# Attention with routed keys on one core: where and in which layout eight lists of kept tokens are made

### What is the reference?

```
x = hidden_states                      # (1, 2048, 128), 16 heads of 8 numbers
h = layernorm(x) * (1 + ca) + sa
q, k, v = split(h @ qkv_w.T + qkv_b)   # (1, 16, 2048, 8) each
score = sigmoid(sigmoid(relu(h @ r_w1.T + r_b1) @ r_w2.T + r_b2))   # one per token and head
keep  = the int(2048 * 0.4) = 819 tokens of the highest score, for each head
w     = softmax(where(keep, q @ k.T / sqrt(8), -1e30))
x     = x + ga * (w @ v)
h     = layernorm(x) * (1 + cb) + sb
x     = x + gb * (squared-relu MLP of the one expert, of 8, that the router names for each token)
```

### What was edited?

All eight lists are made ahead of the loop, and everything that made lists 5 to 7 inside it goes, on all four engines. Three buffers of columns (B1) are used in turn in place of five. The columns, the keys' codes and the constants beside them are laid out with the tile number innermost; codes and token numbers become 16-bit constants (code16, token16), filled by GpSimd. The weights of a list matmul are thereby read at `B1[:, i % 3, :, t]`, one number in every 16. On TensorE `row_to_partition` of a list now comes behind the `index_mm` of the next one, and VectorE's `index` one list later. The load of the experts' weights waits for all eight lists.

```diff
--- before.py
+++ after.py
@@ -55,9 +55,6 @@
 TURN_AFTER = 7
 
 ODD_AFTER, ODD_TURN_AFTER = 7, 9
-
-AHEAD = 5
-LIST_BESIDE = {NQ * (i - 3) + 3: i for i in range(AHEAD, NP)}
 
 
 def slot_of(s):
@@ -226,15 +223,16 @@
         offsets = sb("offsets", [P, 4])
         need = sb("need", [P, 2])
         lo_of = sb("lo_of", [P, H, NT], FP16)
-        key_of = sb("key_of", [P, NP, NT, 2], FP16)
+        key_of = sb("key_of", [P, H, NT], FP16)
         place16 = sb("place16", [P, ROWS, NT], FP16)
         ABUF = sb("ABUF", [P, 2112])
         A1 = ABUF[:, 0:1024].bitcast(FP16).rearrange("p (b e q t) -> p b e q t", b=2, e=2, q=ROWS)
-        B0 = WE.rearrange("p n c -> p (n c)")[:, 0:AHEAD * NT * CODES].bitcast(FP16)\
-            .rearrange("p (i t e c) -> p i t e c", i=AHEAD, t=NT, e=2)
+        B0 = WE.rearrange("p n c -> p (n c)")[:, 0:2 * NT * CODES].bitcast(FP16)\
+            .rearrange("p (b e c t) -> p b e c t", b=2, e=2, t=NT)
+        code16 = sb("code16", [P, CODES, NT], FP16)
+        token16 = sb("token16", [P, NT], FP16)
         by_code = sb("by_code", [2 * CODES, 2, 2 * ROWS])
-        rows16 = sb("rows16", [P, STEPS])
-        B1 = sb("B1", [P, AHEAD, NT, 2, CODES], FP16)
+        B1 = sb("B1", [P, 3, 2 * CODES, NT], FP16)
         idx = sb("idx", [P, NP, STEPS], I32)
         G = sb("G", [P, 2, STEPS, 2 * D])
         KR = sb("KR", [P, 2, 2, STEPS, D])
@@ -315,10 +313,6 @@
 
         def tokens_of(i):
 
-            if i >= AHEAD:
-                n = NQ * (i - 3) + 3
-                return (ST[0:2 * CODES, (KSTEPS * n + 3) % 2, 832:832 + 2 * ROWS],
-                        ST[:, (KSTEPS * (n + 1) + 3) % 2, 896:896 + STEPS])
             return SC[0:2 * CODES, [0, 2][i % 2], 0:2 * ROWS], [OP[:, 0:STEPS], ST[:, 0, 0:STEPS]][i % 2]
 
         def turned_m(n):
@@ -405,9 +399,6 @@
         kv_done = sem("kv_done")
         q_done = sem("q_done")
         idx_mm = sem("idx_mm")
-        columns_late = sem("columns_late")
-        rows_copied = sem("rows_copied")
-        row_sum = sem("row_sum")
         row_mm = sem("row_mm")
         code_copied = sem("code_copied")
         ktr_odd = sem("ktr_odd")
@@ -507,7 +498,7 @@
             load_q(0)
             load_q(1)
             m_rows(0)
-            sp.wait_ge(columns_ready, AHEAD)
+            sp.wait_ge(columns_ready, NP)
             for n, w_part in enumerate((w_fc, w_proj)):
                 sp.dma_start(WE[:, :, HD * n:HD * (n + 1)], w_part.rearrange("n p c -> p n c"))\
                     .then_inc(we_in, 16)
@@ -567,6 +558,11 @@
             nc.gpsimd.tensor_copy(place16[:, :, :], cc("place").rearrange("p (q a) -> p q a", a=1)
                                   .to_broadcast([P, ROWS, NT])).then_inc(place_ready, 1)
             pool.wait_ge(place_ready, 1)
+            nc.gpsimd.tensor_copy(code16[:, :, :], cc("code").rearrange("p (c a) -> p c a", a=1)
+                                  .to_broadcast([P, CODES, NT])).then_inc(place_ready, 1)
+            pool.wait_ge(place_ready, 2)
+            nc.gpsimd.tensor_copy(token16[:, :], token).then_inc(place_ready, 1)
+            pool.wait_ge(place_ready, 3)
             for to, name in ((lane16, "lane"), (number16, "number"), (tile16, "block")):
                 nc.gpsimd.tensor_copy(to[:, :], cc(name)).then_inc(pool_step, 1)
                 pool.wait_ge(pool_step, next_step())
@@ -648,42 +644,8 @@
             gathers(1)
             prep(1)
             prep_v(1)
-            def columns(i):
-
-                done = 3 * (i - AHEAD)
-                pool.wait_ge(idx_mm, i - AHEAD + 1)
-                pool.wait_ge(v_ready, i - 1)
-                by_code_of = B1[:, i % AHEAD].rearrange("p t e c -> p (t e) c")
-                by_tile = B1[:, i % AHEAD].rearrange("p t e c -> p t (e c)")
-                shape = [P, NT * 2, CODES]
-                nc.gpsimd.tensor_tensor(by_code_of, key_of[:, i, :, :].rearrange("p t (e a) -> p (t e) a", a=1)
-                                        .to_broadcast(shape),
-                                        cc("code").rearrange("p (h c) -> p h c", h=1).to_broadcast(shape),
-                                        ALU.subtract).then_inc(columns_late, 1)
-                pool.wait_ge(columns_late, done + 1)
-                nc.gpsimd.tensor_scalar(by_code_of, by_code_of, 0.0, None, ALU.is_equal).then_inc(columns_late, 1)
-                pool.wait_ge(columns_late, done + 2)
-                nc.gpsimd.tensor_tensor(by_tile, by_tile, token.rearrange("p (t c) -> p t c", c=1)
-                                        .to_broadcast([P, NT, 2 * CODES]), ALU.mult).then_inc(columns_late, 1)
-
-            def index(i):
-                pool.wait_ge(rows_copied, i - AHEAD + 1)
-                pool.wait_ge(v_ready, i)
-                if i + 1 < NP:
-                    pool.wait_ge(columns_late, 3 * (i + 1 - AHEAD + 1))
-                nc.gpsimd.tensor_tensor(rows16[:, :], rows16[:, :], row_add[:, STEPS * i:STEPS * (i + 1)], ALU.add)\
-                    .then_inc(row_sum, 1)
-                pool.wait_ge(row_sum, i - AHEAD + 1)
-                nc.gpsimd.tensor_copy(idx[:, i, :], rows16[:, :]).then_inc(idx_ready, 1)
 
             for i in range(2, NP):
-                if AHEAD <= i + 1 < NP:
-                    columns(i + 1)
-                if i >= AHEAD:
-                    index(i)
-                    pool.wait_ge(idx_ready, i + 1)
-                elif i + 1 >= AHEAD:
-                    pool.wait_ge(columns_late, 3)
                 if i >= 3:
                     weighted(i - 3)
                 gathers(i)
@@ -770,13 +732,7 @@
                     act.wait_ge(row_mm, i - 1)
                 nc.scalar.activation(by_code[:, i % 2, :], tokens_of(i)[0], ACT.Copy).then_inc(code_copied, 1)
 
-            def copy_rows(i):
-                act.wait_ge(row_mm, i + 1)
-                if i > AHEAD:
-                    act.wait_ge(idx_ready, i)
-                nc.scalar.activation(rows16[:, :], tokens_of(i)[1], ACT.Copy, scale=float(H)).then_inc(rows_copied, 1)
-
-            for i in range(AHEAD):
+            for i in range(NP):
                 copy_codes(i)
 
             act.wait_ge(ktr_odd, 1)
@@ -844,10 +800,6 @@
                     copy_mt(n + 1)
                 if n >= 1:
                     copy_ot(n - 1)
-                if n in LIST_BESIDE:
-                    copy_codes(LIST_BESIDE[n])
-                if n - 1 in LIST_BESIDE:
-                    copy_rows(LIST_BESIDE[n - 1])
                 weights(n, 4, 3)
                 weights(n, 5, 4)
                 weights(n, 6, 4)
@@ -1030,20 +982,20 @@
             dve.wait_ge(dve_step, next_step())
             v.tensor_copy(lo_of[:, :, :].rearrange("p h t -> p t h"), lo_int[:, :].rearrange("p (t h) -> p t h", h=H))\
                 .then_inc(places_ready, 1)
-            v.tensor_copy(key_of[:, :, :, :].rearrange("p i t e -> p t i e"),
-                          key_int[:, :].rearrange("p (t i e) -> p t i e", i=NP, e=2))\
+            v.tensor_copy(key_of[:, :, :].rearrange("p h t -> p t h"), key_int[:, :].rearrange("p (t h) -> p t h", h=H))\
                 .then_inc(places_ready, 1)
 
             def columns(i):
 
-                shape = [P, NT * 2, CODES]
-                v.tensor_tensor(B0[:, i].rearrange("p t e c -> p (t e) c"),
-                                key_of[:, i, :, :].rearrange("p t (e a) -> p (t e) a", a=1).to_broadcast(shape),
-                                cc("code").rearrange("p (h c) -> p h c", h=1).to_broadcast(shape),
+                shape = [P, 2, CODES, NT]
+                v.tensor_tensor(B0[:, i % 2], key_of[:, 2 * i:2 * i + 2, :].rearrange("p e (c t) -> p e c t", c=1).to_broadcast(shape),
+                                code16[:, :, :].rearrange("p c (a t) -> p a c t", a=1).to_broadcast(shape),
                                 ALU.is_equal).then_inc(column_step, 1)
                 dve.wait_ge(column_step, i + 1)
-                v.tensor_tensor(B1[:, i].rearrange("p t e c -> p t (e c)"), B0[:, i].rearrange("p t e c -> p t (e c)"),
-                                token.rearrange("p (t c) -> p t c", c=1).to_broadcast([P, NT, 2 * CODES]),
+                if i >= 3:
+                    dve.wait_ge(idx_mm, i - 2)
+                v.tensor_tensor(B1[:, i % 3], B0[:, i % 2].rearrange("p e c t -> p (e c) t"),
+                                token16[:, :].rearrange("p (c t) -> p c t", c=1).to_broadcast([P, 2 * CODES, NT]),
                                 ALU.mult).then_inc(columns_ready, 1)
 
             def onehot(i):
@@ -1060,13 +1012,16 @@
                                        row_add[:, STEPS * i:STEPS * (i + 1)], ALU.mult, ALU.add).then_inc(idx_ready, 1)
 
             dve.wait_ge(places_ready, 2)
-            dve.wait_ge(place_ready, 1)
-            for i in range(AHEAD):
+            dve.wait_ge(place_ready, 3)
+            for i in range(NP):
                 columns(i)
                 onehot(i)
-                if i >= 1:
-                    index(i - 1)
```

(38 more changed lines are left out.)

### What does the profiler show before the change?

How to read it: one execution, slowest core, us unless ns; L and a number is a source line. 1 busy time by engine, 2 the same in 40 slices (tenths; PEclk the granted TensorE clock), 3 DMA queues, 4 the chain that set the end, 5 groups by cost and what they waited for, 6 DMA issues and landing times.

```text
span 504.7 us, 9687 instructions
## 1 busy us (share of the span) xinstructions
PE 435.4 (86%) x3332; PEld 189.4 (38%) x3335; DVE 399.1 (79%) x1081; ACT 312.3 (62%) x486; POOL 221.4 (44%) x304
## 2 busy tenths in 40 slices
PE   3676558989999999999999999999999998599882
PEld 3342442223333332333323233333332325289772
DVE  8788958868988888789769958888889996846551
ACT  2525200367877878578668747787877874067662
POOL 3300287573405367358427625435000610177775
PEclk9978555599999999899969969999999999899997
DMA  8032600630100100010010000001000032021210
GB/s 255 1 122 67 165 10 6 225 119 5 35 2 7 35 4 5 5 36 2 6 35 3 7 19 19 5 6 36 1 2 2 2 90 79 2 85 54 64 31 23
DMA packets 20209, 21.15 MB, mean 42 GB/s; under 512 B 5740, under 2 KB 15792, under 8 KB 20160
## 3 DMA queue, kind: packets, MB, share of 16 engines
q1 hardware_dynamic: 14689, 16.13, 10.4%
q0 software_dynamic: 5168, 4.00, 3.7%
q10 hardware_dynamic: 303, 0.40, 0.2%
HBM read 14.42 MB, written 7.27 MB: 43 GB/s over the span
## 4 chain that ended last, share of the span: by engine, by line
PE 65%; DVE 19%; issue 6%; DMA 4%; ACT 3%; POOL 2%; POOLq 0%; SPq 0%; DVEq 0%; ACTq 0%
PE OP L1585 18%; PE ST L1569 13%; DVE tile_max L1107 8%; PE SC L1517 6%; PE SC L1515 5%; PE ST L1738 3%; PE SC L1727 3%; PE ST L1542 2%; PE OP L1593 2%; DMA KV<-rows_dram,owner 2%; DVE PR L977 2%; PE ST L1548 2%; DMA QS<-MT 1%; PE ST L1469 1%; PE ST L1534 1%
## 5 line engine op out<-in xcount | busy, mean ns | idle before, releaser
L1107 DVE TENSOR_REDUCE tile_max<-SC 128x1 f32<-128x410 f32 (+1 forms) x512 | 268.4, 575 | 47.7 <-PE SC L1515 44.1
L823 ACT ACTIVATE PR<-ST 128x1024 f32<-128x1024 f32 (+1 forms) x224 | 210.7, 960 | 52.3 <-PE ST L1569 52.2
L586 POOL DMA_INDIRECT G<-kv_dram,idx x104 | 106.7, 1026 | 142.2 <-ACT PR L823 80.7
L1569 PE MATMUL ST<-QS,KT 51*128 51x512 bf16 (+1 forms) x416 | 116.6, 399 | 1.9 <-DMA QS<-MT 1.5
L1585 PE MATMUL OP<-PR,VS 128*32 128x512 f32 x768 | 107.6, 633 | 0.1
L1515 PE MATMUL SC<-KT,QS 48*128 48x410 bf16 x256 | 79.6, 365 | 3.7 <-ACT KT L794 1.9
L1569 PEld LDWEIGHTS ST<-QS,KT 51*128 51x128 bf16 (+1 forms) x416 | 31.7, 96 | 55.7 <-issue 41.1
L1517 PE MATMUL SC<-KT,QS 48*128 48x409 bf16 x128 | 47.0, 367 | 3.4 <-DVE tile_max L1107 0.2
L1519 PE MATMUL SC<-KT,QS 48*128 48x358 bf16 x128 | 43.5, 340 | 0.7 <-DVE tile_max L1107 0.7
L712 POOL DMA_INDIRECT KV<-rows_dram,owner x23 | 24.2, 1051 | 40.8 <-DVE owner L1351 34.1
L1515 PEld LDWEIGHTS SC<-KT,QS 48*128 48x128 bf16 x256 | 19.4, 95 | 45.8 <-DVE tile_max L1107 30.2
(11 more groups left out here) (269 smaller groups left out, 568.0 us busy)
## 6 DMA issues: line engine op xcount, KB each, us to landing
kv_dram<-KV SPq DMA_DIRECT2D x4, 512.0 KB, 2.9
WE<-in_w_fc SPq DMA_DIRECT2D x1, 2048.0 KB, 9.5
WE<-in_w_proj SPq DMA_DIRECT2D x1, 2048.0 KB, 14.8
G<-kv_dram,idx POOLq DMA_INDIRECT x104, 2.3
q_parts_dram<-QP SPq DMA_DIRECT2D x3, 512.0 KB, 3.7
QS<-q_parts_dram SPq DMA_DIRECT2D x16, 96.0 KB
X<-in_x SPq DMA_DIRECT2D x4, 256.0 KB, 5.9
QS<-q_parts_dram SPq DMA_DIRECT2D x16, 64.0 KB
```

The lines of the kernel that those rows point to most:

```text
L586: pool.indirect_dma_start(G[:, i % 2, slot_of(s), :], None, kv_dram, bass.IndirectOffsetOnAxis(ap=idx[:, i, s:s + 1].bitcast(U32), axis=0) ...
L823: nc.scalar.activation(PR[:, k, 0:cols], ST[:, (KSTEPS * n + k) % 2, 0:cols], ACT.Exp, scale=float(D) ** -0.5).then_inc(exp_done, 1)
L1107: v.tensor_reduce(tile_max[:, n % 2, at_col:at_col + 1], bank(RING_AT["unit", u])[:, 0:410 - f], AX.X, ALU.max).then_inc(s_reduced, 1)
L1569: last = mm(ST[:, at_step % 2, 512 * e:512 * e + 512], KT[rows, i % 2, P * tile:P * tile + P], QS[rows, i % 2, CHUNK * c:CHUNK * (c + 1)], ...
```

### What were the times without the change?

| | us |
|---|---|
| median of 3 runs | 508.46 (504.12 to 512.92) |
| profiled execution | 506.52 |
| its span in the trace | 504.7 |
| PE busy | 435.4 (86%) |
| DVE busy | 399.1 (79%) |
| ACT busy | 312.3 (62%) |
| POOL busy | 221.4 (44%) |

### What was expected?

The prediction took the chain of waits to bound the loop, with TensorE the busiest engine there and setting the pace of the lists ahead. 508.5 - 15.0 + 3.8 = 497.3 us; it predicted 497.5, range 489 to 509.

### Faster or slower?

Run time went down by 2.1%.

| | before | after |
|---|---|---|
| median of 10 runs, us | 508.15 (504.12 to 512.92) | 497.07 (495.60 to 498.94) |
| profiled execution, us | 506.52 | 496.80 |
| its span, us | 504.7 | 495.0 |

The ratio is 0.979, with a 95% interval of 0.976 to 0.982: 11.1 us less by the medians, where 11.0 had been forecast against the first three runs (508.46 to 497.5). The interval is 9.0 to 12.1 us, and 2% (0.980) lies within it. Some executions run one or two per cent longer at a lower clock; the ratios with an interval leave these out, so that a ratio can differ from the quotient of two medians.

A forecast was written before the change was run, and what follows sets the result against it.

The forecast's parts named there:

- The three lists cost the loop 15.0 us: Loop over 32 chunks: six rounds fall from 244.7 to 229.7 us once the last three lists leave.
- Two of the five us a list are matmuls, the rest the clock: Loop: each list costs some 2 us of matmuls, the rest TensorE's clock, granted at 0.83 or lower behind the lists.
- VectorE's two column passes for a list take 0.6 us each: Ahead of the loop: with 16-bit operands and tile innermost, each pass falls from 1.08 to an estimated 0.6 us.
- TensorE then sets the pace: Ahead of the loop: 2.04 us of matmuls and 0.5 of turn per list; first key step at 76.2, not 72.38 us.
- The gathers start 0.8 us earlier: Ahead of the loop: gathers start some 0.8 us earlier, but this is hidden.
- The strongest way to the other side: List matmuls ahead of the loop: unhidden weight loads make 2.04 us some 3.4; eight lists take 11 us more, time 508.
- The rest of the chain moves with it: Behind the first key step: the rest of the chain shifts with its 3.8 us delay.
- the sum of the forecast: Whole kernel: 508.5 less 15.0 from the loop plus 3.8 ahead of it gives 497.3 us.

### Why was the prediction right?

The main cause of the gain: the matmuls of three lists leave the loop, and with them the falls of TensorE's clock that followed them. The loop, measured over six of its eight rounds of four chunks, from the first to the last copy of the turned keys, went from 244.68 to 229.50 us. With these matmuls cut from 16 to one in the kernel before, and all other work for the lists left in place, the loop took 231.80 us and the kernel 494.44; so 12.9 us of the 15.2 are the matmuls and the clock behind them, and 2.3 us all the rest. The own time of the 45 matmuls left out is 5.6 us (three blocks of 1.98 us, 15 of 16 each), which leaves 7.3 us for the clock. It is 8.6 if one counts that the clock fell once in the loop of that run too, for 1.3 us of its 2.3. With the 16 narrow matmuls alone put back three times into the changed kernel it took 509.55 us, and its loop 239.13; with 26 wide ones of a like length instead, 503.42 us and 235.69.

The matmuls put back alone restore 9.6 of the loop's 15.2 us. The difference is in the length of the falls. In the kernel before the clock stood at half for 3.4 us behind the first late list and for 9.5 us or more behind each of the other two; with the matmuls alone it was 3.4 us behind each of the three. In both a microsecond at half clock costs about a third of a microsecond (an estimate: 7.3 to 8.6 us for some 22, 3.3 us for 10). Why two of the falls last so long before stays open.

- *The three lists cost the loop 15.0 us, about 5 each, and all of it goes.* Right in the sum: 15.2. The parts were 3.5, 5.8 and 5.9. The sum was read as the difference between four-chunk rounds with and without a list, which takes in every indirect cost; the busy time of the lists' own matmuls, 5.9 us, would have given less than half.
- *Two of the five us a list are matmuls, the rest the clock.* Right in kind, a little high in size: the clock made 2.4 to 2.9 of 5 on average, the rest of the lists' work 0.3. With only the matmuls put back the clock's part was 1.1 us a block in one profiled execution.
- *VectorE's two column passes for a list take 0.6 us each, by the form of its one-hot pass.* Right: 0.62, for 1.09. The Trainium skill, "VectorE: DVE Perf Modes", section "What auto-detection actually checks", has the faster mode for operands that are all of 16 bits and stepped by one, and the trace agrees: the output was 16 bits wide before too, and only the constants and the layout changed.
- *TensorE then sets the pace, and VectorE's first key step comes 3.8 us later.* Right in kind, 0.5 us too long: 3.27 us later (72.38 to 75.65). One list took 2.44 us and not 2.54, as the turn to partitions shows 0.36 us on the chain and not 0.5. Against that, the cast of the codes, which the forecast left out, went from 0.49 to 0.91 us, and the list matmuls from 2.04 to 2.16 us for 16. The first copy of the turned keys in the loop is 3.17 us later.
- *The gathers start 0.8 us earlier, and that is hidden.* They start 0.5 us earlier (59.93 to 59.43), and hidden it is, since the lists end last.
- *The strongest way to the other side: list matmul weights 32 bytes apart load so slowly that 16 matmuls take 3.4 us.* It didn't happen. A weight load went from 145 to 187 ns and stayed almost all beneath the matmuls; with the old layout put back under eight lists ahead they took 2.04 us again. The Trainium skill, "SBUF — State Buffer", section "Door 1: The DMA port swizzle", says that accesses which leave a 16-byte line at every step pay a penalty; the trace agrees in direction, with 42 ns more for a load, almost all hidden.
- *The rest of the chain moves with it.* In the profiled executions it didn't quite: from the last copy of the turned keys to the end there are 149.4 us before and 151.7 after, 2.3 more. Chain of waits behind the loop, before and then after:

```profile
422.80 1.31 PE SC L1625 x6
```

```profile
411.19 2.57 PE SC L1575 x6
```

The same six filler matmuls (L1625 before, L1575 after; nobody reads what they write) run at full clock before and at half clock after. This is not tied to the change: in the kernel before with the matmuls of the late lists left out, this stretch took 151.9 us, as after. The profile before was 1.6 us under the median of its kernel, so that the spans differ by 9.7 us and the medians by 11.1. By the medians the sum of the forecast, 11.2, holds. That it holds to 0.1 us is luck, as the measured gain is known to within 9.0 to 12.1 us only.

What the layout was worth: with eight lists ahead in the old layout the kernel took 501.76 us, 4.7 more than with both parts; alone in the old place the layout changed nothing that can be measured (508.63 against 507.65 us; the interval goes from 0.9% less to 0.3% more). By the traces it pays only because the lists now stand between the places and the first key step.

### What carries over to other kernels?

Price a small piece of work inside a loop by the difference of whole rounds with and without it, and look at the granted clock of the microseconds behind it, not only at its own instructions: here 2 us of TensorE cost 3.5 to 5.9. Work that runs TensorE thinly may be better off in a stage whose clock is already low: the eight lists run at half clock ahead of the loop, in 2.44 us each, 0.45 us more than the same matmuls alone took in the loop. Before making a stage faster, see what ends last there: the same faster passes gave nothing measurable while gathers ended the stage, and 4.7 us once the lists did.

### What did the runs show of the hardware?

- TensorE's clock fell from its full level (2.4 GHz) to half while the engine was busy all the time, behind 16 matmuls of 64 columns in 2.0 us: 0.55 in the 3.8 us that followed the first late list. With 26 matmuls of 192 columns in 2.28 us it stayed at 1.00 in the ten microseconds around each block. The two blocks differ in their operands too (16-bit floats with numbers 32 bytes apart, against side by side), so which of these keeps the clock was not told apart. The Trainium skill, "TensorE: Matmul & The Clock Gate", section "What's actually happening", has two levels, and activity that releases the lower one; the trace agrees on the levels (eight attention matmuls take 1.91 or 1.00 us). The engine's records show no idle time ahead of this fall from the first list matmul on.

The kernel before, windows in the list block and right behind it:

```profile
206.66:208.70 2.04, 2.04 (x19) 1.82 (x18) 1.29 (x4) 0.33 (x1) 0.99 (x1) 1.00 0.04 10
208.70:212.50 3.80, 3.80 (x20) 0.92 (x20) 1.17 (x2) 1.51 (x4) 0.50 (x1) 0.55 0.02 3
```

- A list matmul takes about 130 ns at either clock: 16 take 2.04 us at half clock ahead of the loop and 2.04 at full clock in it. So the clock doesn't set its pace; whether the reading of numbers 32 bytes apart does was not tried.
- GpSimd's issue of a gather slows while VectorE makes columns, and less so with the shorter passes. Groups of instructions (line, engine, operation, operands, count, busy us, mean ns, idle before) while eight lists were made, with the new layout and with the old one:

```profile
L582 POOL DMA_INDIRECT G<-kv_dram,idx x12 | 13.6, 1134 | 43.8 <-DVE idx L1011 40.4 <-issue 3.4
```

```profile
L582 POOL DMA_INDIRECT G<-kv_dram,idx x12 | 16.6, 1382 | 44.2 <-DVE idx L1013 40.8 <-issue 3.4
```

Once VectorE has turned to other work an issue takes 1.00 us. With the layout alone, changed in the kernel before, the seventh gather was issued at 67.89 us and not at 70.01: 0.4 us as the first came earlier (59.56 against 59.93), the rest by shorter issues. The first key step behind the gathers went from 72.38 to 70.48 us. What in VectorE's passes holds GpSimd up was not taken apart.
